# A transformer block with routed experts: the router's first part moved from its own stage into the last slots of the attention stage

## The chip, the cores and the metric

One core of a Trainium2 chip runs the whole program. The metric is the device time of one execution in microseconds (us), here the median of three. The engines are TensorE (PE), VectorE (DVE), ScalarE (ACT), GpSimd (POOL) and SyncE (SP, which only issues DMAs). Each runs its own queue of instructions in order and waits on semaphores.

## What is computed

16 sequences of 256 tokens, 256 features, in float32:

```
x = x + attention(layernorm(x), ctx)            16 heads of 16, scores * tau + delta, softmax
xf = layernorm(x)                               4096 tokens
p  = softmax(log(clip(sigmoid(xf @ proj_w.T + proj_b) + expert_bias)))     8 experts
the top 2 experts of each token, weights made to sum to 1
each expert keeps its 1280 heaviest tokens
y  = sum over kept pairs of weight * (gelu(xf @ fc1.T + b1) @ fc2.T + b2)  hidden width 512
sh = gelu(xf @ sh1.T + b1) @ sh2.T + b2                                    hidden width 1024
out = x + sh + y
```

Products are made from operands split in a high and a low part (three matmuls for one), so most tensors have a `_hi` and a `_lo`.

## The kernel before, in words

Three program blocks follow each other, with all engines meeting between them: `attention`, `route_and_shared`, `run_experts`.

**Attention** is written out by hand as a list of slots (i, s), s = 0 to 7, i from -3 to 19; `slots` calls each engine's `slot(i, s)` in that order, and each engine works them off in order. Batch i's row maxima are made in slots (i, 0) to (i, 7) (`score_rows` on PE, `row_maxima` on DVE, L498), its transposed scores and exponentials from (i+1, 3) to (i+2, 2) (`score_columns` L629, `exponentials` L401, one pair of heads a slot), its products with the values in `values` (L646), and its output is turned, divided and projected up to slot (i+3, 5), where `add_residual` (L527) puts it in `x_res`; `residual_statistics` (L532) follows at (i+4, 0) and (i+4, 2). After (15, 7) no row maxima are left: the slots (16, 0) to (19, 7) only let the last two batches run out. That part is called the drain below.

**Route and shared** works on 8 supers of 512 tokens. First a router loop goes over them (`super_tiles`, `router_iteration`): DVE normalises a super (L1080), PE turns it (8 transposes, L1268), ACT takes the high part out of the bank (L1012), DVE the low part (L1093), PE makes the logits (6 matmuls of 512 columns, L1253), ACT copies them (L1017), PE turns them back (L1276), DVE adds the bias (L1096). ACT also copies the rows (L1021) and splits the shared weights (L1027), POOL takes their low part (L976) and adds the second bias to `x_res` (L983). SP fills the 10.4 MB of `slots` in HBM with zeros (L934). Only then PE starts the shared layer: 64 groups g, each an `up(g)` (6 matmuls, L1253, into `bank_t`) and a `down(g-2)` (12 matmuls, L1307, into `acc`). One `up` or one `down` is a half; there are 128. ACT makes two gelus for each group (L1042, L1043), POOL the low part for the first `SLOT_TURN` groups (L992), DVE after that (L1244). Between the halves PE runs what DVE needs for the routing: the masks are turned after half `HALF_TURN`, one count for each of 15 search steps after the halves in `HALF_SEARCH`, the limit after `HALF_LIMIT`, sums after those in `HALF_SUMS`:

```
HALF_TURN = 9
HALF_SEARCH = [11 + 2 * r for r in range(SEARCH_STEPS)]
HALF_LIMIT = 42
HALF_SUMS = (43, 46, 49)
SLOT_TURN = 28
```

When DVE has the slot numbers (`slots_ready`, L1235) and POOL has done its last low part, POOL sends the rows to their slots with 64 indirect DMAs (L1001), and SP loads the first expert's rows once all have landed (L952). `drain(s)` on DVE adds the result of super s to `x_res` (L1112).

**Experts** begin with turning those rows (L1648). This block is the same in both kernels.

## Time and profile before

| what | us |
|---|---|
| median of 3 runs | 883.81 |
| the runs | 882.97 to 886.82 |
| the profiled execution, its own time | 885.41 |
| its span in the profile | 883.5 |
| PE busy in the span | 781.5 (88%) |
| DVE busy | 568.2 (64%) |
| ACT busy | 483.1 (55%) |
| POOL busy | 388.1 (44%) |

Times in the rows below are from the start of the span. A row of the timeline has start and length of an instruction or of some of one kind in a row; in square brackets stands how long its engine was idle before it and for whom it waited. A busy share says how long an engine had an instruction in it, not whether anybody waited for it.

### The profile page before, as it was taken

To read this page: it belongs to the slowest core of one execution; us is meant where nothing else is said; L and a number is where in the kernel's file an instruction comes from. 1 tells how busy PE (TensorE), PEld (TensorE's weight loads), DVE (VectorE), ACT (ScalarE), POOL (GpSimd) and SP (SyncE) were. 2 spreads that over 40 slices of the span, in tenths; PEclk is the share of its full clock that TensorE was granted. 3 is DMA by queue.
4 is the path that set the end of the run, shared out by engine and by line. 5 is a ranking of instruction groups with operands and counts; after the bars stand their busy time and mean duration, and the time that the engine had idled before them with its cause. 6 is when DMAs were issued, how large, how long until landed. Compare 5 with 4: busy or idle time off the path is not lost. (4 is left out here: it accounts for less than half of the span.)

```text
span 883.5 us, 17065 instructions
## 1 busy us (share of the span) xinstructions
PE 781.5 (88%) x6124; PEld 657.9 (74%) x6124; DVE 568.2 (64%) x1281; ACT 483.1 (55%) x780; POOL 388.1 (44%) x342
## 2 busy tenths in 40 slices
PE   3689999999999987467899999997999999999893
PEld 2566777777777744355777899996989989989893
DVE  4666788888888763585887633223657757657662
ACT  4237777777777664346334444443655555655551
POOL 5643323333233100566343577770155545546545
PEclk9869999999999999588999999998999999999997
DMA  6987978999867500299000022323363562542212
GB/s 155 145 113 118 124 117 111 121 122 121 122 102 97 77 5 1 75 262 255 2 25 24 15 96 89 112 83 92 102 128 55 131 140 45 134 112 71 67 21 23
DMA packets 84182, 84.11 MB, mean 95 GB/s; under 512 B 14909, under 2 KB 80982, under 8 KB 83088
## 3 DMA queue, kind: packets, MB, share of 16 engines
q1 hardware_dynamic: 69520, 73.28, 43.2%
q0 software_dynamic: 14592, 9.88, 6.6%
q8 instruction: 45, 0.74, 0.4%
q14 instruction: 25, 0.20, 0.1%
HBM read 32.70 MB, written 33.88 MB: 75 GB/s over the span
## 5 line engine op out<-in xcount | busy, mean ns | idle before, releaser
L1495 POOL DMA_INDIRECT out_dram<-y_w,tok x80 | 129.6, 1620 | 152.8 <-DVE y_w L1606 127.1
L498 DVE TENSOR_REDUCE row_max<-bankM 128x4 f32<-128x1024 f32 x128 | 156.9, 1226 | 59.5 <-PE bankM L616 56.7
L401 ACT ACTIVATE probs<-bankS 128x1024 f32<-128x1024 f32 x128 | 131.5, 1027 | 78.0 <-PE bankS L629 77.7
L1536 ACT ACTIVATE e_h_hi<-e_bank_h,fc_b 128x384 fp32r<-128x384 f32 (+1 forms) x96 | 59.3, 618 | 106.7 <-PE e_bank_h L1638 106.6
L1042 ACT ACTIVATE h_parts<-bank_t,sh_b 128x512 fp32r<-128x512 f32 x64 | 44.2, 690 | 110.8 <-PE bank_t L1253 110.8
L1307 PE MATMUL acc<-sh_hi,h_parts 128*128 128x256 f32 x512 | 102.5, 284 | 0.0
L1616 DVE TENSOR_TENSOR e_h_lo<-e_h_f,e_h_hi 128x384 fp32r<-128x384 f32 (+1 forms) x96 | 57.0, 600 | 68.8 <-ACT e_h_f L1539 68.8
L1683 PE MATMUL e_acc<-fc_hi,e_h_hi 128*128 128x256 f32 x320 | 92.0, 287 | 1.9 <-DVE e_h_lo L1616 1.9
L1683 PE MATMUL e_acc<-fc_hi,e_h_lo 128*128 128x256 f32 x320 | 89.2, 279 | 0.0
L1683 PE MATMUL e_acc<-fc_lo,e_h_hi 128*128 128x256 f32 x320 | 89.2, 279 | 0.0
L1307 PEld LDWEIGHTS acc<-sh_hi,h_parts 128*128 128x128 f32 x512 | 84.3, 192 | 2.6
L616 PE MATMUL bankM<-k_st,q_st 50*128 50x256 f32 x512 | 66.5, 339 | 16.7 <-DVE row_max L498 12.1
L1001 POOL DMA_INDIRECT slots_dram<-rows,slot x64 | 71.0, 1110 | 19.4 <-issue 19.4
L616 PEld LDWEIGHTS bankM<-k_st,q_st 50*128 50x128 f32 x512 | 39.6, 191 | 45.3 <-DVE row_max L498 21.6
L1307 PE MATMUL acc<-sh_lo,h_parts 128*128 128x256 f32 x256 | 72.6, 283 | 0.0
L1638 PE MATMUL e_bank_h<-xeT_hi,fc_hi 128*128 128x384 f32 (+1 forms) x192 | 69.4, 361 | 2.5 <-DVE xeT_lo L1560 2.5
L646 PE MATMUL bankV<-probs,v 128*32 128x256 f32 x1024 | 69.2, 388 | 0.7 <-ACT probs L401 0.6
L1244 DVE TENSOR_TENSOR h_parts<-xs,h_parts 128x512 fp32r<-128x512 f32 x36 | 24.9, 692 | 69.8 <-ACT xs L1043 69.8
L1638 PE MATMUL e_bank_h<-xeT_lo,fc_hi 128*128 128x384 f32 (+1 forms) x192 | 69.2, 361 | 0.0
L1638 PE MATMUL e_bank_h<-xeT_hi,fc_lo 128*128 128x384 f32 (+1 forms) x192 | 69.0, 359 | 0.0
L1683 PEld LDWEIGHTS e_acc<-fc_hi,e_h_hi 128*128 128x128 f32 x320 | 60.0, 188 | 5.0 <-DVE e_h_lo L1616 4.0
L992 POOL TENSOR_TENSOR h_parts<-xs,h_parts 128x512 fp32r<-128x512 f32 x28 | 36.7, 1311 | 56.8 <-ACT xs L1043 56.8
(236 smaller groups left out, 2028.5 us busy)
## 6 DMA issues: line engine op xcount, KB each, us to landing
slots_dram<-zero_row SPq DMA_DIRECT2D x1, 10400.0 KB, 44.7
k_st<-k_hi SPq DMA_DIRECT2D x64, 128.0 KB
q_st<-q_hi SPq DMA_DIRECT2D x64, 128.0 KB, 4.2
scratch<-in_fcT_dram SPq DMA_DIRECT2D x8, 1024.0 KB, 4.9
x_res<-in_x_dram SPq DMA_DIRECT2D x16, 256.0 KB, 6.9
ctx_raw<-in_ctxT_dram SPq DMA_DIRECT2D x16, 256.0 KB, 6.9
k_st<-k_lo SPq DMA_DIRECT2D x32, 128.0 KB
q_st<-q_lo SPq DMA_DIRECT2D x32, 128.0 KB, 5.2
```

Of the source, the lines that this page charges most:

```text
L401: act.activation(probs[:, at:at + 2], bankS[:, :, :, :], ACT.Exp, scale=float(DK) ** -0.5).then_inc(exp_done, 1)
L498: dve.tensor_reduce(row_max[:, :, :, pair].rearrange("r c p -> r p c"), bankM[:, :, :, :], AX_X, ALU.max).then_inc(m_free, 1)
L616: ins = pe.matmul(bankM[:, p, c], q[rows, pair, c * P:(c + 1) * P], k[rows, pair, :], start=True, stop=True)
L646: ins = pe.matmul(bankV[32 * j:32 * j + 32, g % 2], v1[b % V_RING][:, c, h], probs[:, h % 8, c], start=(c == 0), stop=(c == TOK_TILES - 1) ...
L1001: pool.indirect_dma_start(out=dram["slots"], out_offset=bass.IndirectOffsetOnAxis(ap=slot[:, k, t:t + 1], axis=0), in_=rows[:, t, :], in_o ...
L1042: act.activation(h_parts[:, j % HB, 0], bank, ACT.Gelu, bias=b1[:, j:j + 1])
L1307: ins = pe.matmul(acc[s % 2][tt // 2][:, tt % 2], h_parts[:, g % HB, part, cols], w2[:, j], start=(j == 0 and q == 0 and tt % 2 == 0), sto ...
L1495: pool.indirect_dma_start(out=dram["out"].rearrange("b s d -> (b s) d"), out_offset=bass.IndirectOffsetOnAxis(ap=tok[m % 3][:, j:j + 1], a ...
L1536: act.activation(h_hi[b][:, 0:cols], bank_h[j % 2][:, 0:cols], ACT.Gelu, bias=b1[m // CH][:, j:j + 1])
L1616: dve.tensor_tensor(h_lo[b][:, 0:cols], h_f[j % 2][:, 0:cols], h_hi[b][:, 0:cols].bitcast(F32), ALU.subtract).then_inc(h_ready, 1)
L1638: ins = pe.matmul(out, lhs, rhs, start=start and k == 0, stop=stop and k == n - 1)
L1683: ins = pe.matmul(acc[m % 2][tt // 2][:, tt % 2], lhs[b][:, at], rhs[f][:, 1, wd], start=(j == 0 and q == 0 and tt % 2 == 0), stop=(j == J ...
```

## The change

The router's work on supers 0 to 6 goes into the drain, and that on super 7 between the first halves of the shared layer. Tables of slots say where: moments (`MOMENT_SLOTS`, on DVE, with the square root on POOL), normalisation (`ROW_SLOTS`, DVE), turning and splitting (`TURN_SLOTS`, PE, ACT and DVE), logits (`Z_SLOTS`, `Z_TURN_SLOTS`). The turned rows lie where the stacks of queries and keys lay. The logits of four supers are made together: 16 matmuls of 512 columns into one bank, whose stationary operand is a window of 128 columns on the padded router weights, moved by 32 columns from super to super, so that each super's logits land in other rows. Batch 15's scores and exponentials are made head by head instead of two heads at once. The shared weights are loaded during attention (w1 is split in the drain, w2 at the start of the block). The second bias is added by POOL in the drain for supers 0 to 3 and by DVE in `drain(s)` for the rest. ACT's copy of the rows goes away. The halves of the routing's steps move.

```diff
+TURN_SLOTS = {(B, 0): 0, (B, 2): 1, (B, 4): 2, (B, 6): 3, (B + 1, 0): 4, (B + 1, 2): 5, (B + 1, 5): 6}
+ROW_SLOTS = {(B - 1, 3): 0, (B - 1, 6): 1, (B, 1): 2, (B, 3): 3, (B, 5): 4, (B, 7): 5, (B + 1, 4): 6}
...
+MOMENT_SLOTS = {(B - 2, 7): 0, (B - 1, 3): 1, (B + 1, 2): 2, (B + 3, 7): 3}
+ZS = 4
+Z_STEP = P // ZS
+Z_SLOTS = {(B + 1, 1): 0}
+Z_TURN_SLOTS = {(B + 1, 3): 0}
...
+def row_moments(dve, turn, res_stats, n):
+    at, sem = MOMENTS[n], turn["sem"]["moments"]
...
+def row_rstd(pool, turn, n):
...
+    pool.tensor_tensor(rstd, var, turn["eps_exp"][:, 1, 0:1].to_broadcast([P, size]), ALU.pow).then_inc(sems["rstd"], 1)
...
+def normalise_rows(dve, turn, x_res, s):
+    dve.wait_ge(turn["sem"]["rstd"], moments_of(s) + 1)
+    for t in range(s * SUPER, (s + 1) * SUPER):
+        ins = dve.tensor_scalar(row_of(turn, t)[:, 0:D], x_res[:, t, :], turn["mu"][:, t:t + 1], turn["rstd2"][:, t:t + 1], ALU.subtract, ALU.mult)
+    ins.then_inc(turn["sem"]["xs"], 1)
...
+def turn_rows(pe, turn, ident, s, banks):
+    pe.wait_ge(turn["sem"]["xs"], s + 1)
+    for half in range(2):
+        if s:
+            pe.wait_ge(turn["sem"]["xT"], 2 * (s - 1) + half + 1)
+        for c in range(DCH):
+            for j in range(2):
+                ins = pe.transpose(banks[half][:, c, j * P:(j + 1) * P], row_of(turn, s * SUPER + 2 * half + j)[:, c * P:(c + 1) * P], ident[:, :])
+        ins.then_inc(turn["sem"]["t_filled"], 1)
...
+def high_rows(act, turn, s, banks):
+    for half in range(2):
+        act.wait_ge(turn["sem"]["t_filled"], 2 * s + half + 1)
+        act.activation(turn["xT_hi"][s][:, :, half * 2 * P:(half + 1) * 2 * P], banks[half], ACT.Identity).then_inc(turn["sem"]["xT_hi"], 1)
...
+def low_rows(dve, turn, s, banks):
+    for half in range(2):
+        at = slice(half * 2 * P, (half + 1) * 2 * P)
+        dve.wait_ge(turn["sem"]["xT_hi"], 2 * s + half + 1)
+        dve.tensor_tensor(turn["xT_lo"][s][:, :, at], banks[half], turn["xT_hi"][s][:, :, at].bitcast(F32), ALU.subtract).then_inc(turn["sem"]["xT"], 1)
...
+def route_logits(pe, turn, n, bank):
+    pe.wait_ge(turn["sem"]["xT"], 2 * ZS * (n + 1))
+    if n:
+        pe.wait_ge(turn["sem"]["z_ready"], n)
+    last = 2 * DCH * ZS - 1
+    for k in range(ZS):
+        for part, key in enumerate(("xT_hi", "xT_lo")):
+            for c in range(DCH):
+                at, step = P - Z_STEP + (part * DCH + c) * P - Z_STEP * k, (k * 2 + part) * DCH + c
+                ins = pe.matmul(bank, turn["pw_st"][:, at:at + P], turn[key][ZS * n + k][:, c], start=(step == 0), stop=(step == last))
+    ins.then_inc(turn["sem"]["z_filled"], 1)
...
+def turn_logits(pe, turn, ident, n, bank):
+    pe.wait_ge(turn["sem"]["z_copied"], n + 1)
+    for j in range(SUPER):
+        ins = pe.transpose(bank[:, j * P:(j + 1) * P], turn["z_rows"][:, j * P:(j + 1) * P], ident[:, :])
+    ins.then_inc(turn["sem"]["z_turned"], 1)
...
+def take_logits(dve, turn, n, bank):
+    dve.wait_ge(turn["sem"]["z_turned"], n + 1)
+    parts = bank.rearrange("p (j k r) -> p j k r", j=SUPER, k=ZS)
+    z = turn["z"][:, :, ZS * SUPER * n:ZS * SUPER * (n + 1)].rearrange("p e (k j) -> p j k e", k=ZS)
+    for j in range(SUPER):
+        ins = dve.tensor_tensor(z[:, j], parts[:, j, :, 0:E_N], turn["pb_eb"][:, 0, None, :].to_broadcast([P, ZS, E_N]), ALU.add)
+    ins.then_inc(turn["sem"]["z_sum"], 1)
+    dve.wait_ge(turn["sem"]["z_sum"], n + 1)
+    for j in range(SUPER):
+        ins = dve.tensor_tensor(z[:, j], parts[:, j, :, E_N:2 * E_N], z[:, j], ALU.add)
+    ins.then_inc(turn["sem"]["z_ready"], 1)
...
+                n = MOMENT_SLOTS.get((i, s), len(MOMENTS) - 1)
+                if n < len(MOMENTS) - 1:
+                    row_rstd(pool, turn, n)
+                n = TURN_SLOTS.get((i, s), EARLY)
+                if n < B2_EARLY:
+                    if n == 0:
+                        pool.wait_ge(rsem["b2_in"], 16)
+                    pool.wait_ge(rsem["xs"], n + 1)
+                    xb = x_res[:, n * SUPER:(n + 1) * SUPER, :]
+                    pool.tensor_tensor(xb, xb, turn["b2_row"][:, None, :].to_broadcast([P, SUPER, D]), ALU.add).then_inc(rsem["b2_added"], 1)
...
             def exponentials(b, pair):
-                act.wait_ge(s_filled, H * b + 2 * pair + 2)
+                act.wait_ge(s_filled, H * b + 2 * pair + (1 if b == B - 1 else 2))
                 if pair >= 4:
                     act.wait_ge(pv_done, QUADS * b + (pair - 4) // 2 + 1)
                 elif live(b - 1):
                     act.wait_ge(pv_done, QUADS * (b - 1) + (pair + 4) // 2 + 1)
                 at = 2 * (pair % 4)
+                if b == B - 1:
+                    act.activation(probs[:, at], bankS[:, 0], ACT.Exp, scale=float(DK) ** -0.5).then_inc(first_head_done, 1)
+                    act.wait_ge(s_filled, H * b + 2 * pair + 2)
+                    act.activation(probs[:, at + 1], bankS[:, 1], ACT.Exp, scale=float(DK) ** -0.5).then_inc(exp_done, 1)
...
+                n = TURN_SLOTS.get((i, s), EARLY)
+                if n < EARLY:
+                    high_rows(act, turn, n, t_banks)
+                n = Z_SLOTS.get((i, s))
+                if n is not None:
+                    copy_logits(act, turn, n, z_bank)
+                if i == B + 1 and s in (6, 7):
+                    c = s - 6
+                    act.wait_ge(rsem["w1_in"], 16)
+                    act.wait_ge(s_filled, H * B)
+                    act.activation(w1_hi[c], w1_raw[c], ACT.Identity).then_inc(rsem["w1_high"], 1)
...
+                if n is not None:
+                    dve.wait_ge(res_ready, MOMENTS[n].stop)
+                    row_moments(dve, turn, res_stats, n)
+                n = ROW_SLOTS.get((i, s))
+                if n is not None:
+                    if n * SUPER <= ROWS_A < (n + 1) * SUPER:
+                        dve.wait_ge(v_filled, B)
+                    normalise_rows(dve, turn, x_res, n)
+                n = TURN_SLOTS.get((i, s))
+                if n is not None:
+                    low_rows(dve, turn, n, t_banks)
+                n = Z_TURN_SLOTS.get((i, s))
+                if n is not None:
+                    take_logits(dve, turn, n, z_bank)
+                if i == B + 2 and s < DCH:
+                    dve.wait_ge(rsem["w1_high"], s + 1)
+                    dve.tensor_tensor(w1_lo[s], w1_raw[s], w1_hi[s].bitcast(F32), ALU.subtract).then_inc(rsem["w1_done"], 1)
...
+                    pe.wait_ge(exp_done, PAIRS * b)
+                elif b < B - 1 and (b or pair):
                     pe.wait_ge(exp_done, PAIRS * b + pair)
                 q, k = q_st[b % Q_RING], k_st[b % K_RING]
+                if b == B - 1:
+                    for p in range(2):
+                        if p == 0:
+                            if pair:
+                                pe.wait_ge(first_head_done, pair)
+                        else:
+                            pe.wait_ge(exp_done, PAIRS * b + pair)
+                        rows = slice(p * HALF, p * HALF + ROWS)
+                        for c in range(TOK_TILES):
+                            ins = pe.matmul(bankS[:, p, c], k[rows, pair, c * P:(c + 1) * P], q[rows, pair, :], start=True, stop=True)
+                        ins.then_inc(s_filled, 1)
+                    return
                 for c in range(TOK_TILES):
...
+                if n is not None:
+                    turn_rows(pe, turn, ident, n, t_banks)
+                n = Z_SLOTS.get((i, s))
+                if n is not None:
+                    route_logits(pe, turn, n, z_bank)
+                n = Z_TURN_SLOTS.get((i, s))
+                if n is not None:
+                    turn_logits(pe, turn, ident, n, z_bank)
...
-HALF_TURN = 9
-HALF_SEARCH = [11 + 2 * r for r in range(SEARCH_STEPS)]
-HALF_LIMIT = 42
-HALF_SUMS = (43, 46, 49)
-SLOT_TURN = 28
+HALF_TURN = 22
+HALF_SEARCH = [24 + 11 * r // 4 for r in range(SEARCH_STEPS)]
+HALF_LIMIT = 65
+HALF_SUMS = (66, 69, 72)
+SLOT_TURN = 36
```

In `route_and_shared` the router loops go and this comes:

```diff
+            for n in range(2):
+                pool.wait_ge(w_high, n + 1)
+                pool.tensor_tensor(low[n], raw[n], high[n].bitcast(F32), ALU.subtract).then_inc(w2_done, 1)
...
+            act.wait_ge(rsem["w2_in"], 2 * 16)
+            for n in range(2):
+                act.activation(high[n], raw[n], ACT.Identity).then_inc(w_high, 1)
...
                     act.activation(h_parts[:, j % HB, 0], bank, ACT.Gelu, bias=b1[:, j:j + 1])
+                    if isinstance(s, int) and j == 0:
+                        act.wait_ge(w2_done, 1)
                     act.activation(h_f[:, j % 2], bank, ACT.Gelu, bias=b1[:, j:j + 1]).then_inc(h_act, 1)
+                    if isinstance(s, int) and j == 0:
+                        high_rows(act, turn, LAST, t_banks)
+                    if isinstance(s, int) and j == 1:
+                        copy_logits(act, turn, LAST // ZS, z_bank)
+                    if isinstance(s, int) and j == 2:
+                        act.wait_ge(sig_in, 1)
+                        act.activation(z[:, :, :], z[:, :, :], ACT.Sigmoid).then_inc(sig_done, 1)
...
+                if s >= B2_EARLY:
+                    xb = x_res[:, s * SUPER:(s + 1) * SUPER]
+                    dve.tensor_tensor(xb, xb, b2_row[:, None, :].to_broadcast([P, SUPER, D]), ALU.add).then_inc(b2_late, 1)
+                    dve.wait_ge(b2_late, s - B2_EARLY + 1)
                 dve.wait_ge(y_done, (s + 1) * JC)
+                if s < B2_EARLY:
+                    dve.wait_ge(rsem["b2_added"], s + 1)
                 for m in range(SUPER // 2):
                     t = s * SUPER + 2 * m
                     ins = dve.tensor_tensor(x_res[:, t:t + 2], acc[s % 2][m][:, :, :], x_res[:, t:t + 2], ALU.add)
...
-            search_steps(0, 6)
+            search_steps(0, 3)
             drain(0)
-            search_steps(6, 13)
+            search_steps(3, 8)
             drain(1)
-            search_steps(13, SEARCH_STEPS)
+            search_steps(8, 14)
+            drain(2)
+            search_steps(14, SEARCH_STEPS)
...
+                if s == 0 and j in (0, JC // 2):
+                    pe.wait_ge(w2_done, 1 + j // (JC // 2))
+                if j == 0 and s == 1:
+                    pe.wait_ge(rsem["z_ready"], NS // ZS)
...
                     up(g)
                 elif g >= 2:
                     down(g - 2)
+                if half == 3:
+                    turn_rows(pe, turn, ident, LAST, t_banks)
+                if half == 5:
+                    route_logits(pe, turn, LAST // ZS, z_bank)
+                if half == 7:
+                    turn_logits(pe, turn, ident, LAST // ZS, z_turn_bank)
```

The order of the instructions, at three places. **PE, slots (16, 0) to (16, 2)**, before. `bankS` holds the scores, `bankD` and `bankM` serve turning, `bankM` is free here:

```order
L629 MATMUL bankS<-q_st,k_st 128x256 [waits exp_done]
L629 MATMUL bankS<-q_st,k_st 128x256 x3
L655 MATMUL bankD<-ident,max_hl 32x128 [waits o_ready,max_hl_ready]
L655 MATMUL bankD<-ident,max_hl 32x128
L629 MATMUL bankS<-q_st,k_st 128x256 [waits exp_done]
L629 MATMUL bankS<-q_st,k_st 128x256 x3
L646 MATMUL bankV<-probs,v_2 32x256 [waits u_ready,exp_done]
L646 MATMUL bankV<-probs,v_2 32x256 x7
```

And with the change (line numbers are those of the changed kernel):

```order
L896 MATMUL bankS<-q_st2,k_st2 128x256 [waits exp_done]
L896 MATMUL bankS<-q_st2,k_st2 128x256 x3
L922 MATMUL bankD<-ident,max_hl 32x128 [waits o_ready,max_hl_ready]
L922 MATMUL bankD<-ident,max_hl 32x128
L202 MATMUL bankM<-ident,rows_a 128x128 [waits r_pw_split,r_xs,qf_ready,m_free]
L202 MATMUL bankM<-ident,rows_a 128x128 x7
L896 MATMUL bankS<-q_st2,k_st2 128x256 [waits exp_done]
L896 MATMUL bankS<-q_st2,k_st2 128x256 x3
L913 MATMUL bankV<-probs,v1_2 32x256 [waits u_ready,exp_done]
L913 MATMUL bankV<-probs,v1_2 32x256 x7
```

The eight transposes of super 0 stand in front of the scores of the next pair. Seven supers come in so, and the logits' 16 matmuls behind `values` in slot (17, 1).

**DVE, slots (17, 3) to (18, 3)**, before (the low part of batch 14's output, its residual, the two divisions of batch 15, statistics, the low part of batch 15's output):

```order
L520 TENSOR_TENSOR oT_lo<-bankD,oT_hi 128x512 [waits oT_hi_ready]
L527 TENSOR_TENSOR x_res<-bankA,x_res 128x512 [waits bo_added,y_filled]
L511 RECIPROCAL recip<-bankD 128x16 [waits uT_filled]
L515 TENSOR_TENSOR o<-bankD,recip 128x256 [waits oT_filled,recip_ready]
L511 RECIPROCAL recip<-bankD 128x16 [waits uT_filled]
L515 TENSOR_TENSOR o<-bankD,recip 128x256 [waits recip_ready]
L532 BN_STATS res_stats<-x_res 128x6 [waits x_added] x2
L520 TENSOR_TENSOR oT_lo<-bankD,oT_hi 128x512 [waits oT_hi_ready]
```

With the change:

```order
L746 TENSOR_TENSOR oT_lo<-bankD,oT_hi 128x512 [waits oT_hi_ready]
L251 TENSOR_TENSOR scratch<-bankA0,pb_eb 128x4x8 [waits r_z_turned]
...
L191 TENSOR_SCALAR rows_b<-x_res,mu,rstd2 128x256 [waits r_rstd]
L191 TENSOR_SCALAR rows_b<-x_res,mu,rstd2 128x256 x3
L753 TENSOR_TENSOR x_res<-bankA1,x_res 128x512 [waits bo_added,y_filled]
L216 TENSOR_TENSOR q_st2<-bankM,q_st2 128x2x256 [waits r_xT_hi] x2
L737 RECIPROCAL recip<-bankD 128x16 [waits uT_filled]
L741 TENSOR_TENSOR o<-bankD,recip 128x256 [waits oT_filled,recip_ready]
L737 RECIPROCAL recip<-bankD 128x16 [waits uT_filled]
L741 TENSOR_TENSOR o<-bankD,recip 128x256 [waits recip_ready]
L758 BN_STATS res_stats<-x_res 128x6 [waits x_added]
L832 TENSOR_TENSOR sh1_lo<-scratch,sh1_hi 128x1024 [waits r_w1_high] x2
```

Between the residual of batch 14 and the division of batch 15 stands the low part of super 6 (`q_st2`), which waits for ACT, which waits for PE's turning of it, which waits for the normalisation just above.

**PE, the start of the second block**, with the change (before, the router loop stood here):

```order
L1422 MATMUL bank_t1<-xT_0,sh1_lo 128x512
L202 MATMUL bank_z<-ident,rows_last 128x128 [waits r_xT,r_xs]
L202 MATMUL bank_z<-ident,rows_last 128x128 x3
L202 MATMUL bank_r<-ident,rows_last 128x128 [waits r_xT]
L202 MATMUL bank_r<-ident,rows_last 128x128 x3
L1422 MATMUL bank_t0<-xT_0,sh1_hi 128x512 [waits f_h_act]
```

The first two `up`s run at once, then super 7 is turned before the third.

## Rows read from the trace of the kernel before

**Rows 1.** Windows: us, busy time (instructions) of each engine, PEclk, DMA share, GB/s

```profile
324.90:357.40 32.50, 22.45 (x210) 14.67 (x206) 10.12 (x25) 15.04 (x19) 0.02 (x1) 0.89 0.01 2
357.40:409.60 52.20, 30.24 (x143) 23.46 (x144) 32.98 (x64) 25.03 (x37) 33.66 (x21) 0.74 0.81 203
527.60:608.00 80.40, 80.40 (x523) 72.62 (x521) 22.98 (x34) 35.50 (x56) 53.11 (x49) 1.00 0.27 90
```

**Rows 2.** Timeline, PE and ACT: first `up`, gelus of groups 6, 36, 63, experts' first transposes

```profile
409.68 0.48 PE L1253 MATMUL bank_t<-xT_hi,sh_hi 128*128 128x512 f32 x1
...
434.60 0.69 ACT L1042 ACTIVATE h_parts<-bank_t,sh_b 128x512 fp32r<-128x512 f32 x1 [2.41 <-PE bank_t L1253]
...
527.65 0.69 ACT L1042 ACTIVATE h_parts<-bank_t,sh_b 128x512 fp32r<-128x512 f32 x1 [1.55 <-PE bank_t L1253]
...
603.79 0.69 ACT L1042 ACTIVATE h_parts<-bank_t,sh_b 128x512 fp32r<-128x512 f32 x1 [1.55 <-PE bank_t L1253]
...
610.26 1.09 PE L1648 MATMUL e_bank_t<-ident,scratch 128*128 128x128 f32 x4 [2.26 <-PEq L828]
```

**Rows 3.** Timeline, POOL, DVE, SP: first send, two in the middle, the last, the load

```profile
505.10 1.18 POOL L1001 DMA_INDIRECT slots_dram<-rows,slot  x1 [0.19 <-issue]
...
527.97 0.97 POOL L1001 DMA_INDIRECT slots_dram<-rows,slot  x1 [0.30 <-issue]
528.95 0.69 DVE L1244 TENSOR_TENSOR h_parts<-xs,h_parts 128x512 fp32r<-128x512 f32 x1 [2.13 <-ACT xs L1043]
529.25 1.24 POOL L1001 DMA_INDIRECT slots_dram<-rows,slot  x1 [0.30 <-issue]
...
594.10 1.24 POOL L1001 DMA_INDIRECT slots_dram<-rows,slot  x1 [0.30 <-issue]
...
597.07 0.39 SPq L952 DMA_DIRECT2D scratch<-slots_dram  x1
```

**Rows 4.** DMA issues: out, in, queue, count, KB each, median us to landing

```profile
scratch<-slots_dram SPq DMA_DIRECT2D x4, 520.0 KB, 6.3
```

**Rows 5.** Timeline, DVE: one of the row maxima of batch 15

```profile
319.13 1.23 DVE L498 TENSOR_REDUCE row_max<-bankM 128x4 f32<-128x1024 f32 x1 [1.06 <-PE bankM L616]
```

**Rows 6.** Groups of the drain, 324.90 to 357.40: busy us, mean ns, idle before

```profile
L401 ACT ACTIVATE probs<-bankS 128x1024 f32<-128x1024 f32 x11 | 11.3, 1023 | 6.6 <-PE bankS L629 6.5
...
L520 DVE TENSOR_TENSOR oT_lo<-bankD,oT_hi 128x512 fp32r<-128x512 f32 x3 | 2.1, 692 | 10.1 <-ACT oT_hi L419 10.1
```

**Rows 7.** Groups of the router loop, 357.40 to 409.60

```profile
L1080 DVE TENSOR_SCALAR xs<-x_res,mu,rstd 128x256 f32<-128x256 f32 (+1 forms) x32 | 21.0, 722 | 4.3 <-ACT rows L1021 3.3 <-PE bank_t L1268 1.0
...
L1093 DVE TENSOR_TENSOR xT_lo<-bank_t,xT_hi 128x512 fp32r<-128x512 f32 (+1 forms) x16 | 10.3, 681 | 4.2 <-ACT xT_hi L1012 4.2
...
L1012 ACT ACTIVATE xT_hi<-bank_t 128x512 fp32r<-128x512 f32 (+1 forms) x16 | 9.1, 596 | 22.8 <-PE bank_t L1268 22.8
...
L1096 DVE TENSOR_TENSOR scratch<-bank_r,pb_eb 128x32 f32 (+1 forms) x7 | 1.3, 180 | 1.2 <-PE bank_r L1276 1.2
```

**Rows 8.** Timeline, PE: a super's transposes and two matmuls of the logits

```profile
388.58 1.03 PE L1268 MATMUL bank_t<-ident,xs 128*128 128x128 f32 x8
...
398.15 0.39 PE L1253 MATMUL bank_z<-xT_lo,pw_hi 128*128 128x512 f32 x1
398.38 0.39 PE L1253 MATMUL bank_z<-xT_hi,pw_lo 128*128 128x512 f32 x1
```

**Rows 9.** Timeline, DVE: the routing's last piece, its start and end

```profile
495.23 1.00 DVE L1213 TENSOR_TENSOR_SCAN scratch<-ones,bank_z 128x32 f32<-128x32 bf16 x8 [0.53 <-PE bank_r L1340]
...
501.84 0.49 DVE L1235 CAST slot<-slot_f 128x32 uint32<-128x32 f32 x1
```

**Rows 10.** Timeline, DVE and POOL: normalisation beside POOL's additions, and one without

```profile
375.68 7.52 DVE L1080 TENSOR_SCALAR xs<-x_res,mu,rstd 128x256 f32 x4 [0.75 <-PE bank_t L1268]
...
375.91 7.13 POOL L983 TENSOR_TENSOR x_res<-x_res,sh_b 128x1024 f32 x3
...
390.66 1.38 DVE L1080 TENSOR_SCALAR xs<-x_res,mu,rstd 128x256 f32 x4 [2.50 <-ACT rows L1021]
```

425 lines of the change are left out of this document (204 added, 221 removed).

## The prediction

> **What bounds the kernel now.** I read the windows by stage first. The drain (324.90 to 357.40) has PE busy for 22.45 us of 32.50, the router loop (357.40 to 409.60) for 30.24 of 52.20 at a granted clock of 0.74, and from 527.60 to 608.00 the shared layer keeps it busy for 80.40 of 80.40 at 1.00 [rows 1]. So there is room for work in the drain, a stage of 52 us that the change empties, and a PE-bound stage behind it. The reader should see that the last is about to lose that title.
>
> The timeline of PE and ACT gives the pace: the first `up` starts at 409.68, group 6 (half 12) has its gelu at 434.60, group 36 (half 72) at 527.65, group 63 at 603.79 [rows 2]. The last two are 27 groups apart, 2.82 us a group, so 1.41 us a half. The experts' first transposes start at 610.26.
>
> Then the second chain of the stage, on POOL: 64 sends from 505.10 to 595.34 (594.10 + 1.24), 90.2 us, 1.41 each, and SP issues the experts' load at 597.07 [rows 3]. A load of that kind lands after 6.3 us [rows 4], at 603.4. That is 6.9 us before 610.26. **This slack is what decides**: all that the shared layer gains beyond it must be gained by the sends too, and these start when DVE has the slot numbers, not when PE starts.
>
> **The drain, term by term.** The base is the end of attention, 357.1 (the window of the router loop begins at 357.40).
>
> DVE first. Ahead of slot (16, 0) the change puts a split of the small router weights (3 short ones, 0.6), two sets of moments (6 small instructions each, 1.0 by the 0.18 of an addition [rows 7]) and the rows of supers 0 and 1 (1.4 each, the one at 390.66 [rows 10]), in all 0.6 + 2.0 + 2.8 = 5.4 us on the engine that makes the row maxima. One of these had been idle for 1.06 before it, waiting for PE [rows 5]; I let idle time take in 1.5 and charge **+3.9**.
>
> PE next, through (16, 0) to (17, 2). Added are six turnings of eight transposes, 1.03 each, 6.2, and 16 matmuls of the logits, which come 0.23 apart (398.15 to 398.38), 3.7 [rows 8]. In return batch 15's scores and exponentials go head by head: of the 11 exponentials of 1.02 us in the drain each had ACT idle for 0.6 before it, waiting for scores [rows 6], and with one head in work while the other's scores are made I expect about 3.4 back. 9.9 - 3.4 = **+6.5**. The idle ten microseconds of PE in the drain don't swallow the rest, since they lie behind these very waits: a turning stands in front of the next pair's scores, which ACT waits for.
>
> The tail. DVE's division of batch 15 now stands behind the logits' sum (8 additions of 0.18, 1.4), the rows of super 6 (1.4 [rows 10]) and the low part of super 6, which waits for PE's turning (1.0), for ACT's high part (0.6) and takes 1.3 itself [rows 7, 8]: 5.7, of which some 0.9 lies in time that DVE waited anyhow: **+4.8**. The projection's low part of batch 15 stands behind two pieces of `w1_lo` (1.15 each by DVE's 0.69 for half the size [rows 6]); the wait for ACT, which that instruction had (10.1 over three [rows 6]), covers half: **+1.1**. The last moments now stand before the barrier: **+1.0**.
>
> Sum: 3.9 + 6.5 + 4.8 + 1.1 + 1.0 = 17.3; attention ends at 374.4, the first `up` starts at S = 374.7, which is 35 us earlier.
>
> **The shared stage.** The first halves carry super 7 (turning, logits, their turning back), the high part of w2 on ACT, its low part on POOL, which takes 2.4 for each half, and the tables of the sigmoid. Before, the gelu of half 12 came 24.9 us after the first `up` [rows 2]; counted through with the added pieces it comes at S + 25.7. From there to half 72 it took 93.05 us, of which 60 x 1.41 = 84.6 is PE's own pace; 8.4 went to the routing's matmuls and to PE waiting for search steps set two halves (2.82 us) apart. They are now 2.75 halves apart, 3.9 us, so I leave 6: half 72 at S + 25.7 + 90.6 = 491.0, before at 527.65. But the last sums stood after half 49 before, and now stand after half 72. From the last sums to the slot numbers it is 7.1 us (495.23 to 502.33 [rows 9]) and 0.3 of PE: ready at 498.4, POOL's low parts (up to group 36) done by then. **The sends start at 498.4, not 35 us but only 6.7 us earlier.** The earlier start of the shared layer is spent on a later place of the search.
>
> The sends themselves. They alternate, 0.97 and 1.24, each with 0.30 of issue; the longer one is the one beside DVE's low part (528.95 beside 529.25 [rows 3]). As a mechanism of this kernel: one send in two is stretched while DVE reads its two operands. The shared layer's halves run to 80.4 us behind half 72 [rows 1], to 571.4; by then 52 sends are out, and the last 12 meet no low part and take 1.27 each: 88.5 us in all, end at 586.9. Landing and issue 1.7 (595.34 to 597.07), load 6.3 [rows 3, 4]: the experts' first transposes at 594.9 instead of 610.26, **15.4 us earlier**. PE waits for some 20 us before them. The third block is the same.
>
> The Trainium skill ("SBUF — State Buffer", SBUF: two separate sides) has a rule that fits the pattern: the shared port pair between DVE and GpSimd is an exclusive lock, and descriptors of GpSimd's DMAs wait for it. By that rule, read strictly, every send would go at 1.27 when DVE is quiet; by the rows alone I could as well have kept 1.41, which would make the gain 13.7.
>
> The profiled execution took 885.4 and lies 1.6 above the median. 885.4 - 15.4 = 870.0 for it, and for the median 883.8 - 15.4 = **868.4**.
>
> Bounds of what the rows don't show: the drain's added work costs at least nothing beyond the tail (+7, below) and at most what it took alone (+38, below); a send costs 1.27 to 1.41; the early halves of the shared layer could lose nothing or another 5 us to missing cover.
>
> **The rivals.**
> 1. *The drain takes the work in.* PE's turnings fall into waits, and only the tail and part of DVE's work stay: +7 in place of +17.3. S = 364.4, gain 25, **858**. For it speaks PE's idle 10 us and ACT's 17 of the drain [rows 1]; against it that each turning stands in front of scores. 20%.
> 2. *POOL and DVE get in each other's way.* In the trace before, four normalisations took 7.52 us while POOL added the bias (375.91, 7.13 for three), against 1.38 alone [rows 10]. POOL's four additions (2.38 each, 9.5) now run in the drain beside DVE's chain. If DVE waits for all of that, the gain is 15.4 - 9.5 = 5.9: **878**. Against it: after slot (16, 0) DVE has idle time. 13%. The Trainium skill ("GPSIMD Engine Reference", Key points) says that GpSimd shares its SBUF interfaces with VectorE; the row agrees.
> 3. *Nothing overlaps: slower.* If the router's work costs in the drain what it cost in its loop, 43 of the 52 us for eight supers (9 are setup), seven cost 7/8 x 43 = 37.8. Then S = 397, the sends start 123.7 later at 520.6. The point from which it decides: 610.26 - 8.0 - 90.2 = 512.1 for the first send, S = 388.4, that is a drain longer by 31 us. At S = 397 it is 8.5 slower: **892**. Against it: that loop ran half idle in a chain of four engines, at a clock of 0.74. 4%.
> 4. *PE stays the bound.* The sends keep up, all of the shared layer's 36.6 us comes through: **847**. It needs the sends to end at 565.7, 67.3 us for 64, 1.05 each, less than the 0.97 + 0.30 of the shortest. 4%.
>
> **How the numbers follow.** My forecast, with the sends as the bound of the stage, has 59%. The range goes from rival 1 to rival 2: 857 to 878. Faster by over 0.5% (4.4 us, about what a measurement of this kernel can tell) are the forecast and rivals 1, 2 and 4, but the low end of rival 2 is near that bound: 0.91. Same: 0.05, slower: 0.04.
>
> **What would show it.** First `up` near 375; gelu of group 36 near 491; first send near 498, last ending near 587, a pair of sends at 2.82 us until the shared layer ends near 571 and 2.54 after it; PE idle some 20 us before the experts' transposes near 595. It would be wrong if these transposes come right behind the last `down` (then PE is the bound), or if the first send is not a fixed 124 us behind the first `up`.

## The result and the profile after

The changed kernel took 873.83 us (median of 4, 870.33 to 875.07) against 883.39 for the kernel before (880.75 to 886.82). The ratio is 0.987, with a 95% interval of 0.984 to 0.991: faster by 1.3%, some 11 us (the two medians lie 9.6 us apart). The profiled execution took 872.81; 870.0 had been predicted for it, and 868.4, a gain of 15.4, for the median.

The windows of the changed kernel, cut at the first `up` (377.50), the predicted first send (498.40), a time just before the end of the last `down` (which ends at 581.68) and the experts' first transposes:

```profile
core 0: us, PE busy (x) PEld busy (x) DVE busy (x) ACT busy (x) POOL busy (x), PEclk, DMA share, GB/s
324.90:377.50 52.60, 39.28 (x330) 27.78 (x323) 36.28 (x92) 27.15 (x48) 9.53 (x6) 0.90 0.06 21
377.50:498.40 120.90, 113.34 (x692) 98.58 (x693) 82.63 (x269) 54.74 (x83) 53.45 (x42) 0.97 0.39 103
498.40:581.10 82.70, 80.74 (x512) 73.17 (x511) 33.00 (x53) 34.23 (x54) 60.10 (x56) 0.98 0.27 91
581.10:598.84 17.74, 0.58 (x5) 0.41 (x5) 1.29 (x2) 0.02 (x1) 8.19 (x9) 0.57 0.31 99
```

The drain and the router loop took 84.8 us before [rows 1]; they take 52.6 now. The last window is new: PE has nothing in it but the end of the last `down`. POOL still sends.

The timeline of the changed kernel, the rows that answer to [rows 2, 3] (gelus of groups 6, 36 and 63; sends: first, two in the middle, last; SP's load; the experts' transposes):

```profile
377.52 0.71 PE L1422 MATMUL bank_t<-xT,sh_hi 128*128 128x512 f32 x2 [2.65 <-PEq L262]
...
406.89 0.69 ACT L1230 ACTIVATE h_parts<-bank_t,sh_b 128x512 fp32r<-128x512 f32 x1 [1.56 <-PE bank_t L1422]
...
496.53 0.69 ACT L1230 ACTIVATE h_parts<-bank_t,sh_b 128x512 fp32r<-128x512 f32 x1 [1.55 <-PE bank_t L1422]
...
577.41 0.69 ACT L1230 ACTIVATE h_parts<-bank_t,sh_b 128x512 fp32r<-128x512 f32 x1 [1.57 <-PE bank_t L1422]
...
504.25 1.18 POOL L1211 DMA_INDIRECT slots_dram<-rows_a,slot  x1 [7.90 <-issue]
...
528.22 1.23 POOL L1211 DMA_INDIRECT slots_dram<-rows_a,slot  x1 [0.30 <-issue]
529.76 0.97 POOL L1211 DMA_INDIRECT slots_dram<-rows_a,slot  x1 [0.30 <-issue]
...
590.76 0.97 POOL L1211 DMA_INDIRECT slots_dram<-rows_last,slot  x1 [0.30 <-issue]
...
593.09 0.39 SPq L1189 DMA_DIRECT2D scratch<-slots_dram  x1
...
598.84 1.94 PE L1801 MATMUL e_bank_t<-ident,scratch 128*128 128x128 f32 x8 [17.16 <-PEq L1082]
```

PE starts the shared layer 32.2 us earlier than before; POOL starts sending 0.85 us earlier; the experts start 11.4 us earlier. The bracket of the last row is the one to look at: 17.16 us idle, where it was 2.26 [rows 2]. PE's sequencer (PEq) is named as releaser; what PE waited for is the load that SP issued at 593.09, and that load waited for the sends.

The 11.4 us are three pieces. The sends start 0.85 us earlier (504.25 against 505.10). The 64 of them take 2.8 us less (87.5 against 90.2). And 7.8 us is time by which the sends' chain had ended ahead of PE in the kernel before: from the end of the last send to the transposes it was 14.9 us there, since PE was still busy, and is 7.1 now, the landing and the load alone. Most of the gain is that slack being used up.

### The profile page after: what moved, and what is told of

Its sections match the earlier page's. It is cut to its first block and busy times, and to the rows that moved or that the text cites. A ratio compares the mean times of both kernels' runs of the same rounds, so it can differ in the third digit from the quotient of the medians.

```text
span 870.9 us, 16838 instructions
## 1 busy us (share of the span) xinstructions
PE 770.4 (88%) x6084; PEld 650.0 (75%) x6084; DVE 569.2 (65%) x1307; ACT 472.8 (54%) x775; POOL 382.8 (44%) x346
## 5 line engine op out<-in xcount | busy, mean ns | idle before, releaser
L616 ACT ACTIVATE probs<-bankS 128x1024 f32<-128x1024 f32 x120 | 123.3, 1027 | 78.8 <-PE bankS L896 78.7
L1204 POOL TENSOR_TENSOR h_parts<-w_raw,h_parts 128x512 fp32r<-128x512 f32 x36 | 47.1, 1311 | 65.3 <-ACT w_raw L1233 65.3
L913 PE MATMUL bankV<-probs,v 128*32 128x256 f32 x1024 | 71.1, 396 | 0.1
L1836 PEld LDWEIGHTS e_acc<-fc_lo,e_h_hi 128*128 128x128 f32 x320 | 60.2, 188 | 1.0
L1836 PEld LDWEIGHTS e_acc<-fc_hi,e_h_lo 128*128 128x128 f32 x320 | 60.1, 188 | 0.0
```

Source lines behind the costliest of these rows:

```text
L616: act.activation(probs[:, at:at + 2], bankS[:, :, :, :], ACT.Exp, scale=float(DK) ** -0.5).then_inc(exp_done, 1)
L913: ins = pe.matmul(bankV[32 * j:32 * j + 32, g % 2], v1[b % V_RING][:, c, h], probs[:, h % 8, c], start=(c == 0), stop=(c == TOK_TILES - 1) ...
L1204: pool.tensor_tensor(h_parts[:, b, 1], h_f[:, b % 2], h_parts[:, b, 0].bitcast(F32), ALU.subtract).then_inc(h_ready, 1)
L1836: ins = pe.matmul(acc[m % 2][tt // 2][:, tt % 2], lhs[b][:, at], rhs[f][:, 1, wd], start=(j == 0 and q == 0 and tt % 2 == 0), stop=(j == J ...
```

## The experiments

Runs differ by up to 4 us in where attention stands in the span. So the times in this table are us from the start of the fourth row maximum of batch 13 (281.24 in the changed kernel, 280.90 before). Five kernels with the same code up to the first `up` (the changed kernel, half_sends, early_search, w2_low_after_rows, small_low) give 95.7 to 96.3 for it, so a difference under 0.6 says nothing. Four others, which share the code of tail_order up to there, spread more: 92.9, 94.5, 94.4 and 94.2. The clock granted to PE in the drain differs from run to run of the same code, and below stands what it did in the runs where it matters.

| kernel | first `up` | gelu 6 | first send | experts | ratio to before (95%) |
|---|---|---|---|---|---|
| before | 128.8 | 153.7 | 224.2 | 329.4 | |
| the changed kernel | 96.3 | 125.7 | 223.0 | 317.6 | 0.987 (0.984 to 0.991) |
| half_sends | 95.9 | 125.2 | 222.6 | 302.4 | 0.972 (0.968 to 0.976) |
| early_search | 95.9 | 125.2 | 214.3 | 310.3 | 0.980 (0.975 to 0.984) |
| w2_low_after_rows | 96.2 | 122.8 | 220.2 | 315.8 | 0.987 (0.983 to 0.990) |
| logits_late | 96.5 | 125.6 | 223.0 | 318.6 | 0.987 (0.983 to 0.991) |
| one_logit_matmul | 94.1 | 124.3 | 221.7 | 316.3 | 0.985 (0.983 to 0.987) |
| tail_order | 92.9 | 123.4 | 220.9 | 315.5 | 0.985 (0.983 to 0.987) |
| small_bias | 94.7 | 124.0 | 221.4 | 316.0 | 0.986 (0.983 to 0.989) |
| small_low | 95.7 | 125.0 | 222.4 | 313.0 | 0.986 (0.983 to 0.989) |
| three_moves | 94.5 | 121.0 | 208.1 | 304.1 | 0.975 (0.972 to 0.979) |
| three_moves_tight | 94.4 | 120.9 | 207.9 | 304.4 | 0.974 (0.972 to 0.976) |
| full_in_psum | 94.2 | 120.7 | 207.7 | 299.6 | 0.966 (0.964 to 0.969) |
| full_in_psum_load_late | 93.4 | 119.9 | 206.9 | 298.8 | 0.968 (0.964 to 0.971) |

**half_sends: what ends the stage?**

```diff
-                for k in range(2):
+                for k in range(1):
```

> The changed kernel with only the first expert's copy of each row sent (32 sends instead of 64; the second expert's rows are left out, so their slots stay zero). Theory S (in the changed kernel the 64 sends end the stage, PE waits 17.2 us for them): the experts' first transposes start right behind the last down, near 583.5 instead of 598.8, and the whole is 15 us faster than the changed kernel, ratio to the kernel before 0.970. Rival P (PE sets the end of the stage and the wait is for something else, such as the expert's weights or the barrier): 598.8 stays, ratio 0.987.

The transposes came at 582.46 with 2.32 of idle time before them; in the table the experts start 15.2 us earlier. Theory S stands: in the changed kernel the sends end the stage, and PE could have ended it 15 us sooner.

**early_search: are the sends late because the search is?**

```diff
-HALF_SEARCH = [24 + 11 * r // 4 for r in range(SEARCH_STEPS)]
-HALF_LIMIT = 65
-HALF_SUMS = (66, 69, 72)
-SLOT_TURN = 36
+HALF_SEARCH = [24 + 2 * r for r in range(SEARCH_STEPS)]
+HALF_LIMIT = 55
+HALF_SUMS = (56, 59, 62)
+SLOT_TURN = 32
```

> The changed kernel with the 15 search steps 2 halves apart instead of 2.75 and limit and sums 10 halves earlier (POOL's share of the low parts ends at group 32). Theory S: the slot numbers are there 10 halves (14.1 us) earlier less some 6 us that PE now waits for search steps, first send near 496 instead of 504.25, experts' first transposes near 590.5, ratio to before 0.978. Rival P (PE sets the end): PE's added waits make it 6 us slower than the changed kernel, ratio 0.994.

With the sums at other halves, DVE's additions of supers 2 and 3 (`drain(2)`, `drain(3)`) had to move too: `drain(2)` stands between the sums, `drain(3)` in the loop behind.

First send 495.69, transposes 591.62. PE's waits between 404 and 500, first of the changed kernel, then of this one:

```profile
PE bank_z L1492 <- DVE marks L1379: 1.6, 2, 1.0
PE bank_z L1481 <- DVE scratch L1350: 0.7, 2, 0.5
```

```profile
PE bank_z L1480 <- DVE scratch L1350: 5.7, 10, 1.1
PE bank_z L1491 <- DVE marks L1377: 1.4, 2, 0.8
```

Columns: total, times, longest. PE paid 5.0 us more for the search steps, and the kernel still gained 7.3 in the table, since that time was taken from an engine that waits at the end.

**w2_low_after_rows: the collision at the start of the shared stage.**

```diff
+            pool.wait_ge(rsem["xs"], NS)
             for n in range(2):
                 pool.wait_ge(w_high, n + 1)
```

> The changed kernel, but POOL's two low parts of w2 wait until DVE has normalised super 7. Theory C (the 5.25 us for three normalisations at 378.82 are DVE held up by POOL): the four take 1.4 us, the turning of super 7 starts 4 us earlier (near 381.5 instead of 385.4), the first send 3 to 4 us earlier, ratio 0.983. Rival (the normalisation is slow for another reason, such as the clock or cold code): it takes 5 us again, and POOL's later low part delays the first down, so nothing is gained or 2 us lost.

The rows of super 7 on DVE and POOL's low parts of w2, first in the changed kernel, then here:

```profile
378.82 6.52 DVE L191 TENSOR_SCALAR rows_last<-x_res,mu,rstd 128x256 f32<-128x256 f32 x4 [1.63 <-POOL rstd L185]
...
379.16 2.41 POOL L1199 TENSOR_TENSOR sh_lo<-w_raw,sh_hi 128x1024 fp32r<-128x1024 f32 x1
381.54 2.38 POOL L1199 TENSOR_TENSOR sh_lo<-w_last,sh_hi 128x1024 fp32r<-128x1024 f32 x1
```

```profile
376.83 1.48 DVE L191 TENSOR_SCALAR rows_last<-x_res,mu,rstd 128x256 f32<-128x256 f32 x4 [1.63 <-POOL rstd L185]
...
378.39 2.36 POOL L1200 TENSOR_TENSOR sh_lo<-w_raw,sh_hi 128x1024 fp32r<-128x1024 f32 x1 [1.19 <-DVE rows_last L191]
```

6.52 us became 1.48, gelu 6 came 2.9 us earlier and the first send 2.8. Theory C holds. The experts got 1.8 of that by the traces, since the 64 sends took 88.5 instead of 87.5; the ratio can't tell this kernel from the changed one.

**logits_late and one_logit_matmul: do PE's 16 matmuls cost their length?**

```diff
-Z_SLOTS = {(B + 1, 1): 0}
-Z_TURN_SLOTS = {(B + 1, 3): 0}
+Z_SLOTS = {(B + 2, 3): 0}
+Z_TURN_SLOTS = {(B + 2, 7): 0}
```

> The changed kernel, but the 16 matmuls of the logits of supers 0 to 3 stand behind the turning of batch 15's output in the drain instead of in front of the scores of a pair, and their turning back behind the last projection. Theory D (a PE instruction in front of scores costs its whole length): the end of attention comes 4 us less 1 to 2 earlier, first up near 375 instead of 377.5, first send 2.5 us earlier. Rival (those matmuls lay in time that the tail waits for DVE anyway): first up at 377.5 or up to 2 us later.

The first four of the matmuls, first in the changed kernel's place, then in logits_late:

```profile
352.80 1.19 PE L228 MATMUL bankA<-xT,pw_st 128*128 128x512 f32 x4
```

```profile
366.61 2.06 PE L228 MATMUL bankA<-xT,pw_st 128*128 128x512 f32 x4
...
366.60:374.10 7.50, 7.50 (x31) 6.22 (x30) 2.71 (x4) 1.20 (x2) 0.00 (x0) 0.68 0.00 0
```

They took 2.06 for 1.19: PE had been waiting for DVE twice just before, and the granted clock of the window was 0.68 (part of it at 1.2 instead of 2.4 GHz), where it was 1.00 from 352.80 to 356.80. The 16 lasted from 366.61 to 372.8, in a gap of 2.65. In return the 12 matmuls of the last projection, right behind them, ran at 1.00 and took 1.59 us, where the changed kernel has them at 0.50 and 2.89. What was gained in front was paid behind; the first `up` stayed. This run can't separate the theories.

one_logit_matmul does, with `route_logits` cut to its first matmul for the supers 0 to 3.

> The changed kernel with one matmul instead of 16 for the logits of supers 0 to 3 in the drain (15 left out, those logits are then partial). Theory D (PE's 16 matmuls in front of scores cost their length): exponentials of batch 15 end 3.8 us earlier and the first up too, near 373.7. Rival (the tail waits for DVE, as logits_late could be read): the exponentials end earlier, but the first up comes at 377.5 less 1 at most.

The first `up` came 2.2 us earlier: less than 3.8, more than 1. The exponentials of batch 15 ended 2.6 us earlier (356.55 against 358.41, and 0.7 by which attention stood later in this run), so by this pair of traces a third of the matmuls' length was hidden already there. The pair is not exact: in the five kernels with the changed kernel's code these exponentials end 76.1 to 77.2 behind the start of the table, here 74.6, so the matmuls cost 1.5 to 2.6 there and 1.6 to 2.2 at the first `up`. That they cost less than their 3.7 holds either way.

**tail_order: what stands in front of the last division.**

```diff
-TURN_SLOTS = {..., (B + 1, 5): 6}
-ROW_SLOTS = {..., (B + 1, 4): 6}
+TURN_SLOTS = {..., (B + 1, 7): 6}
+ROW_SLOTS = {..., (B + 1, 5): 6}
...
-                if i == B + 2 and s < DCH:
+                if i == B + 2 and s in (3, 4):
```

> The changed kernel with three pieces of the drain's tail in another place: the rows of super 6 behind the residual of batch 14, turning and low part of super 6 behind both divisions of batch 15, w1_lo behind the low part of batch 15's output. Theory T (they stand in front of what ends the drain: +4.8 and +1.1 of the prediction): first up 3 us earlier, near 374.5 instead of 377.5. Rival (DVE had only waited there for PE, the order costs nothing): first up at 377.5.

The first `up` came 3.4 us earlier than in the changed kernel, but not all of that is the order. The last projection, first in tail_order, then in three_moves, which has the same code up to here (the first of its 12 matmuls and the last):

```profile
370.55 0.36 PE L848 MATMUL bankA<-w_hi_vo,oT_hi 128*128 128x256 f32 x1 [2.34 <-issue]
...
371.94 0.28 PE L848 MATMUL bankA<-w_hi_vo,oT_lo 128*128 128x256 f32 x1
```

```profile
370.14 0.55 PE L848 MATMUL bankA<-w_hi_vo,oT_hi 128*128 128x256 f32 x1 [2.04 <-issue]
...
372.62 0.41 PE L848 MATMUL bankA<-w_hi_vo,oT_lo 128*128 128x256 f32 x1
```

The 12 matmuls take 1.67 us at a granted clock of 1.00 in tail_order, 2.89 at 0.50 in three_moves and in the changed kernel. So 1.2 of the 3.4 is the clock that this run happened to get. The three other kernels with this order have the first `up` 1.8 to 2.1 us before the changed kernel's. The order is worth some 2 us: theory T holds in kind, its 3 us are not shown. The first send got 2.1 in tail_order.

**small_bias: rival 2 in the drain.** POOL's additions are on 2 columns.

> The changed kernel with POOL's four additions of the second bias in the drain made on 2 columns of 256 only (the rest of the bias of supers 0 to 3 is left out). Rival 2 of the prediction (POOL's additions hold DVE up in the drain, up to 9.5 us): first up up to 9 us earlier. What the trace of the changed kernel suggests: one copy of the maxima took 1.30 instead of 0.18 beside such an addition, so first up 1.1 us earlier, ratio 0.986.

The cast of the last maxima, beside an addition of POOL's in the changed kernel, then in small_bias:

```profile
330.60 1.30 DVE L730 CAST max_hl<-row_max 128x32 fp32r<-128x32 f32 x1
```

```profile
330.02 0.18 DVE L730 CAST max_hl<-row_max 128x32 fp32r<-128x32 f32 x1
```

The cast is held until POOL's addition ends: it ends at 331.90, the addition (329.51, 2.35 long) at 331.86. The first `up` came 1.6 us earlier than in the changed kernel, 1.0 to 1.6 than in the five with its code, of the 9.5 that rival 2 had charged.

**small_low and full_in_psum: what stretches a send?** In small_low, DVE's low parts from group 36 on are on 2 columns.

> The changed kernel with DVE's low parts from group 36 on made for 2 columns of 512 only (the rest of these low parts is left out). Theory W (a send is stretched by DVE reading two operands in SBUF): every send goes at 0.97 + 0.30, 64 in 81.5 us instead of 87.5, experts' first transposes near 592.8, 6 us earlier, ratio 0.980. Rival (the longer sends are the longer descriptors or HBM writes): they alternate as before, 87.5 us, ratio 0.987.

The 64 sends took 83.5 us (503.85 to 587.33) instead of 87.5. Of the five longer ones left, the first is 1.18 long in every kernel, and the others stand beside the additions of `drain`. So most of the stretching comes from the low part on 512 columns; full_in_psum asks which property of it:

```diff
+            act.wait_ge(banks_free, 1)
+            with act.Fori(SLOT_TURN // JC, NS) as s:
+                hidden(s, full_banks)
...
-                dve.tensor_tensor(h_parts[:, g % HB, 1], h_f[:, g % 2], h_parts[:, g % HB, 0].bitcast(F32), ALU.subtract).then_inc(h_ready, 1)
+                dve.tensor_tensor(h_parts[:, g % HB, 1], full_banks[g % 2], h_parts[:, g % HB, 0].bitcast(F32), ALU.subtract).then_inc(h_ready, 1)
```

> three_moves_tight, but from group 32 on ScalarE writes the full hidden values into the two PSUM banks that the routing has left, so DVE's low part reads one operand in PSUM and one in SBUF. Theory W (a send is stretched by DVE reading two operands in SBUF): the sends go at 1.28 throughout, 82 to 83 us instead of 89.4, PE's wait of 6.95 before the experts' first transposes falls to some 2.3 (its own end), the whole is 4.6 us faster than three_moves_tight: ratio to before 0.969. Rival (any low part on DVE stretches a send, wherever its operands lie): 0.974 as there.

```profile
529.76 0.97 POOL L1215 DMA_INDIRECT slots_dram<-rows_b,slot  x1 [0.30 <-issue]
530.66 0.69 DVE L1420 TENSOR_TENSOR h_parts<-bank_r,h_parts 128x512 fp32r<-128x512 f32 x1 [2.12 <-ACT bank_r L1237]
531.04 0.97 POOL L1215 DMA_INDIRECT slots_dram<-rows_b,slot  x1 [0.30 <-issue]
...
581.15 1.94 PE L1808 MATMUL e_bank_t<-ident,scratch 128*128 128x128 f32 x8 [2.33 <-PEq L1083]
```

The low part is as long as before (0.69) and starts within 0.4 us of a send as before [rows 3], but that send stays at 0.97. 64 sends take 83.9 us (489.31 to 573.25) with the full work done, against 89.4 in three_moves_tight; 60 of them are 0.97 long. PE waits 2.33 us in front of the transposes: it is the bound again.

Besides the first, three sends of this run are long, 1.69 to 1.86, and they make the test a second time. One of them, with the DVE instructions beside it:

```profile
517.57 1.69 POOL L1215 DMA_INDIRECT slots_dram<-rows_b,slot  x1 [0.30 <-issue]
...
517.20 1.22 DVE L1279 TENSOR_TENSOR x_res<-x_res,b_row 128x1024 f32<-128x1024 f32 x1
518.45 1.29 DVE L1286 TENSOR_TENSOR x_res<-acc,x_res 128x512 f32<-128x512 f32 x2
```

Each of the three meets an addition of the second bias (L1279), which reads both operands in SBUF. The five sends that meet only additions of `acc` (L1286), with one operand in PSUM, or these and a low part, stay at 0.97. In full_in_psum ScalarE also writes to PSUM instead of SBUF; that this isn't what frees the sends is seen from small_low, where ScalarE writes as before.

**three_moves_tight and three_moves: the moves together.** Limit and sums are at 54; 55, 57, 60 in the one, at 55; 56, 59, 62 in the other.

> The changed kernel with the search steps 2 halves apart as in early_search, POOL's low parts of w2 behind the rows of super 7 as in w2_low_after_rows, the tail's order as in tail_order, and limit and sums another 1 to 2 halves earlier (54; 55, 57, 60). Theory S (the sends end the stage and start a fixed chain behind the first up): first send 495.7 - 3.8 - 3 - 2.5 = 486.4, experts' first transposes near 582, the shared layer ends near 576 and PE waits some 3 us; ratio to before 0.967. Rival (PE's waits for search steps grow by what the sends gain, and PE becomes the bound): transposes near 588, ratio 0.975.

> three_moves_tight with limit and sums one to two halves later again (55; 56, 59, 62). Theory S: first send 2.8 us later than there less what PE and DVE waited, about 493.5 on the same count, transposes as much later, ratio 0.976. Rival (the DVE chain, not the halves, sets the time of the slot numbers): first send at 491, ratio 0.974.

The first send stands at 207.9 and 208.1 in the table: drawing the sums together brought nothing. One step of the search in three_moves_tight, beside a low part of POOL:

```profile
461.06 1.25 DVE L1348 TENSOR_TENSOR cand<-bound,step 128x4 uint32<-128x4 uint32 x1 [0.22 <-DVE bound L1360]
461.01 1.29 POOL L1206 TENSOR_TENSOR h_parts<-w_raw,h_parts 128x512 fp32r<-128x512 f32 x1 [2.33 <-ACT w_raw L1235]
```

Without POOL this instruction on 4 columns takes 0.16 us; here it ends when POOL's does (462.31 and 462.30). In three_moves_tight 9 such small instructions of the routing take over 0.8 us beside a low part of POOL, in three_moves 5. The last step of the search starts at 184.4 in the one and 182.5 in the other, counted as in the table; the closer sums make that up (the last begins at 200.2 and 201.4), and one of the nine, behind it, takes 1.0 back. It is the same collision as at the start of the stage, in a third place. The changed kernel has 8 of these, the kernel before 10 (beside POOL's low parts); no run takes them out, so what they cost the first send is not shown.

Together the moves bring 13 us over the changed kernel. The 582 expected were missed by 3.6 (585.6, when the 2.0 is taken off by which attention stood later in that run): the first send by 2.7 and the 64 sends by 1.9, with 89.4 for 87.5, less 1.0 for the way from the last send to the transposes.

**full_in_psum_load_late: a load beside attention.** The load of w1 is issued in slot (15, 1) instead of (12, 6).

> full_in_psum with the load of the shared layer's w1 (1024 KB) issued in slot (15, 1) instead of (12, 6). Theory L (in the changed kernel PE waits 1.2 us for the load of the negated maxima, issued 3.5 us behind that 1024 KB load, which puts everything behind batch 13 some 1.4 us later): that wait is gone and all that follows is 1.4 us earlier, experts' first transposes at 305.5 us behind the 80th row maximum's start at 217.17 less 58.4, that is 1.4 us less between that maximum and the transposes (364.0 before this, now 362.6); ratio to before 0.965. Rival (the wait comes from elsewhere, or the later load meets another one): 364.0 stays.

In the changed kernel PE has this row, the kernel before none like it:

```profile
282.39 0.50 PE L896 MATMUL bankS<-q_st,k_st 52*128 52x256 f32 x4 [1.23 <-DMA q_st<-max_neg]
```

With the later load it is gone, and the next row maximum starts 2.26 us behind the one before it instead of 3.73. So theory L is right on the wait. What it is worth at the end this pair can't tell. From the 80th maximum to the transposes it is 363.2 instead of 364.0, but the clock differs twice on the way: between the last row maximum and the last exponential PE had 0.89 and took 30.3 us, in full_in_psum 1.00 and 28.2; and the last projection ran at 1.00 in 1.67 us, in full_in_psum at 0.50 in 2.89. The median (854.90) is that of full_in_psum (854.81).

## Why the prediction was right, and where its sizes were off

It was right in the mechanism: the sends bound the stage, and of 32 us that PE starts earlier 11 are left. half_sends showed it by removing half of them, early_search by starting them sooner. How the gain is made up was forecast less well: 6.7 by an earlier start of the sends, 1.7 by shorter ones and 6.9 of slack were predicted; 0.85, 2.8 and 7.8 came.

| step | predicted | measured | how |
|---|---|---|---|
| loads beside attention | 0 | +1.5 | the maximum behind it, 284.98 against 283.16, less 0.3 of offset |
| DVE to the last row maximum | +3.9 | +4.3 | 329.35 against 323.24 (the same group as [rows 5]), less 0.3 and 1.5 |
| PE to the end of batch 15's exponentials | +6.5 | +7.8 | 358.41 against 344.47, less the above; 1.1 of it is the cast beside POOL |
| to the division of batch 15 | +4.8 | +4.2 | 366.46 against 348.32 |
| to its residual (w1_lo) | +1.1 | +1.1 | 374.90 against 355.63 [rows 6 had the waits] |
| to the end of attention (moments) | +1.0 | +0.8 | 377.19 against 357.11 |
| first `up` | 374.7 | 377.52 | |
| gelu 6 behind the first `up` | 25.7 | 29.4 | |
| from there to gelu 36 | 90.6 | 89.6 | |
| to the first send | 7.4 | 7.7 | |
| 64 sends | 88.5 | 87.5 | |
| to the experts' transposes | 8.0 | 7.1 | |
| experts' first transposes | 594.9 | 598.84 | |

The drain's rows are good to about 1 us: by the five kernels with the changed kernel's code, the time from the last row maximum to the last exponential varies from 28.2 to 29.4.

The two rows that moved between kernels, the last exponential and the residual of batch 15, first before, then with the change:

```profile
343.45 1.02 ACT L401 ACTIVATE probs<-bankS 128x1024 f32<-128x1024 f32 x1 [0.62 <-PE bankS L629]
```

```profile
357.80 0.61 ACT L614 ACTIVATE probs<-bankS 128x512 f32<-128x512 f32 x1
...
374.90 0.69 DVE L753 TENSOR_TENSOR x_res<-bankA,x_res 128x512 f32<-128x512 f32 x1 [3.04 <-PE bankA L847]
```

**The 3.9 us too little on the stage** are three terms. First, the drain's 17.3 were 19.7, and attention stood 0.3 later. Of the missing 2.4, 1.5 is a term that the sum did not have: the load of w1, moved into attention, was costed at nothing without naming what it meets in the queue, and it met the negated maxima. Another 1.1 is POOL's addition beside the cast; the rest of the drain's misses nearly cancel, which is luck. Second, gelu 6 came 3.7 us later than counted; 2.9 of that is POOL's low part of w2 beside DVE's rows of super 7, as w2_low_after_rows showed. The prediction had read this very collision in the kernel before [rows 10], and had placed it in the drain as rival 2, where it cost 1.0 to 1.6 (small_bias); that the same pair meets again at the start of the shared stage it did not ask. Third, three terms the other way, 1.0, 1.0 and 0.9: the way to half 72, the sends, and their landing with the load.

**What did not show in the time.** The prediction had the shared layer end near 571 and PE idle some 20 us; it ended at 581.68, and PE idled 17.16. Of these 10 us 5.5 had come by gelu 36; the rest is behind it, where the layer needed 85.2 us for the 80.4 taken over from the kernel before. PE waits 2.0 us there for DVE's first low part (L1413), which stands behind the routing's last piece, and its clock is 0.87 from 496.53 to 510.00. As the sends bound the stage, this cost nothing here. The prediction's own sign, a first send 124 us behind the first `up`, came out at 126.7; w2_low_after_rows, with the collision out, has 123.9.

**The terms of PE and of the tail.** That a PE instruction in front of scores costs its whole length was too much: the 16 matmuls cost 1.5 to 2.6 us up to the exponentials and 1.6 to 2.2 up to the first `up`, not 3.7. The term as a whole was still 1.3 too small; 1.1 of that is the cast. The order of tail_order gave some 2 back of the 5.9 charged to the division and to w1_lo; the other pieces were not taken out alone.

**The sends.** 0.97 and 1.24 in turn, and 1.27 each once DVE is quiet, was right; that it is the two operands in SBUF is now shown. From 581.83 on the changed kernel's last 8 sends are 1.28 apart, and those of full_in_psum nearly all. The Trainium skill ("SBUF — State Buffer", SBUF: two separate sides) has the pair of ports as a lock that a DVE instruction takes in a 2-port mode, or with two inputs in SBUF against a GpSimd instruction that reads SBUF; it tells the wait of a DMA's descriptors for the first kind only. The traces agree with the lock where POOL computes: the held cast and the held step of the search end with POOL's instruction. For the sends they show more than the section tells: a subtraction with two inputs in SBUF stretches them too.

**The rivals.** Rival 1 (the drain takes the work in) and rival 3 (nothing overlaps) are out by the first `up`: +19.7 in place of +7 or +38. Rival 3's S = 397 doesn't follow from its own 37.8 (357.1 + 37.8 + 0.3 = 395.2, so 891 and not 892); nothing hangs on it. Rival 4 would have needed sends in 67 us. Of the range, 873.8 stands in its upper half, since the misses in the drain and at the shared stage's start outweigh the three the other way.

The gain came out at 11.4 of 15.4 predicted in the trace, and the third block another 1.2 (from the transposes to the end of the execution 275.15 before, 273.97 now). That says nothing: with the same code in this block, the kernels above take from 272.1 (half_sends) to 276.6 (w2_low_after_rows) for it.
